# Delta attention in a two-layer decoder: one ScalarE table set for Exp and Ln, SiLU's set requested ahead of the gate, and a masked copy of the last level's queries

## The chip, the cores and the metric

The kernel runs as one program on one core of a Trainium2 chip. The metric is the device time of one execution in microseconds; the median of three runs before the change is 6961.89 us (6960.28 to 6986.48). Engine names below are those of the profile: PE is TensorE, PEld its weight loads, DVE is VectorE, ACT is ScalarE, POOL is GpSimd, SP is SyncE.

## The reference

The program is a decoder of two layers on x of 64 sequences x 64 tokens x 256 channels: attention, cross-attention and a mixture of experts, then delta attention, a second cross-attention and a second mixture. Only the delta attention (`_L1_attn_ref`) is touched. Cut to what matters, with 16 heads and 128 channels per head:

```python
q, k, v = (short_conv(x @ W.T, conv) for W, conv in ...)      # 4 causal taps, then SiLU
v_hat = einsum('bthk,vk->bthv', k, Wsv); e = v_hat - v
s = stack([sqrt(sum(e*e)), sum(abs(e)), 1 - cosine(v_hat, v)])  # three features of a token and head
beta = sigmoid(mlp_b(s)); amp = mlp_a(s)                        # mlp = silu(s @ W1.T + b1) @ W2.T + b2
g = -exp(A_log) * softplus(k / |k| * amp + dt_bias)
qn, kn = q / |q|, k / |k|
def step(S, (q_t, k_t, v_t, g_t, b_t)):
    S = S * exp(g_t)[..., None]
    delta = (v_t - k_t @ S) * b_t
    S = S + outer(k_t, delta)
    return S, (q_t * scale) @ S
o = rmsnorm(scan(step, ...)) * norm_w * sigmoid(x @ Wg1.T @ Wg2.T + bg2)
out = o @ Wo.T
```

## The kernel before

Six phases run one after the other; `delta_attention` (line 2061) is the fourth and takes more than half of the time. It cuts the work into 128 **units**: one head (16) by one group of 8 sequences, that is 512 tokens (8 groups). Channels lie on the 128 partitions and the 512 tokens in the free dimension.

A unit passes through six **stages** A to F, and one **step** of the program treats six units at once, one in each stage (`run_units`; the steady steps are a loop of two steps, one for each half of the double buffers). Each engine has its own list of calls per step (`tensor_step`, `vector_step`, `scalar_step`, `pool_step`), written out by hand; that list is the order in which the engine issues, and semaphores hold it to the other engines. There is no scheduler.

- Stage A: PE projects keys, values and queries (`projection`, L2857, order KEY, VALUE, QUERY); for each, ACT applies the first tap (`first_tap`, L2697) and DVE the other three (`taps`, L2484). KEY and VALUE share one PSUM bank, so PE starts VALUE once DVE has done the taps of KEY (`conv_ready`).
- Stage B: ACT applies SiLU to the three (`silu`, L2761); PE guesses the values (`value_guess`, L2862); DVE and ACT make products (`errors` L2491, L2492; `guess_squares` L2680 to L2684; `squares` L2766 to L2768), POOL one (L2398); PE adds them up over channels (`sums`, L2871), ACT copies the result (`sums_out`, L2703), PE turns it (L2878), ACT copies it (`turned_sums`, L2709), POOL computes the features (L2337 to L2362), PE turns them (L2883), and PE and ACT run the little MLP (`hidden_layer` L2888, `hidden` L2717 with SiLU, `second_layer` L2894, `beta_and_amp` L2723, L2724 with Tanh). POOL scales (`decay_scale`, L2370), PE spreads the rates over channels (`spread`, L2900).
- Stage C: the softplus and the decays. DVE makes z (L2496), ACT takes Abs, Exp, Relu and Ln (`decay_sizes` L2730, L2732; `decay_logs` L2737, L2738), DVE and POOL the rest of the logarithm's accuracy (L2500, L2502, L2388, L2393), ACT the last Exp into `d_pre` (`decays`, L2743). DVE then builds keys and queries for six **levels** (`level_keys`): level l joins neighbouring blocks of 2^l tokens into one of 2^(l+1). PE multiplies them (`level_product`, L2922) and DVE takes each result out of PSUM (`masked`, L2549 to L2558): a part for the keys, times a mask, and a part for the queries, copied into `d_QT`.
- Stage D: five rounds of PE product, ACT copy (`copy_t`, L2689), PE product, DVE subtraction and transpose (`next_w`, L2566, L2568) invert the triangle.
- Stage E: PE multiplies the inverse with the queries (L2954), ACT and DVE copy the halves (`inverse_out`, `d_mT`, L2748 and L2576), PE forms the outputs (`outputs`, L2961); ACT squares them (`squared`, L2753) and applies the gate's Tanh (`gate`, L2667), PE projects (`out_projection`). Stage F adds to x on POOL (L2308).

The mask of a level, `masks_i`, is one on the rows (keys) of the earlier half of a block and zero on the others. For levels 0 to 4 `masked` copies the queries under it; for level 5, the last, before the change, it copies all rows (L2558):

```python
nc.vector.copy_predicated(qdst, mi, src[:, :, 0]).then_inc(sems["filled"], 1)   # L2551, levels 0 to 4
nc.vector.tensor_copy(qdst, src[:, :, 0]).then_inc(sems["filled"], 1)           # L2558, level 5
```

ACT's functions come in table sets, one of which is active; where the next function is not in the active set, the build puts an ACT_TABLE_LOAD ahead of the ACTIVATE. In the steady step before there are four: ahead of Exp (L2732), of Ln (L2738), of the last Exp (L2743) and of the MLP's SiLU (L2717).

Of the kernel before, what the change touches and what calls it, by code (L numbers as in the profile page):

```python
# [2054 lines left out]
def wait_count(eng, sem, value):  # L2055

    if not isinstance(value, int) or value > 0:
        eng.wait_ge(sem, value)

def delta_attention(nc, x_sb, ident, w):
    with ExitStack() as ctx:
# [17 lines left out]
        masks_i = mem.sbuf("d_masks_i", [P, LEVELS, HALF], I32)  # L2080
# [80 lines left out]
        def nth(u, per, k):  # L2161

            return (u.n - 1) * per + k
# [34 lines left out]
        with nc.Block() as block:  # L2198
# [244 lines left out]
            def _(dve):  # L2443
# [87 lines left out]
                def masked(C, l):  # L2531
                    i, s = C.i, 2 ** l
                    dve.wait_ge(sems["level_ps"], nth(C, LEVELS, l // 2 * 2 + 2))
                    at = l % 2 * 4 * S
                    src = ps_level[l // 2 % 2][:, at:at + 4 * S].rearrange("p (j m n s) -> p j m n s", j=4, m=2, s=s)
                    shape = [P, 4, HALF // s, s]
                    ndst = (NT[:, l - 1, :, :] if l else N0[:, 1, :, :]).rearrange("p j (n two s) -> p j n two s", two=2, s=s)[:, :, :, 1, :]
                    qdst = QT[i][:, :, :].rearrange("p j (n two s) -> p j n two s", two=2, s=s)[:, :, :, 1, :]
                    if l > 0:
                        wait_count(dve, sems["t_ps"], nth(C, LEVELS - 1, l) - (LEVELS - 1))  # L2540
                    if l == 0:
                        wait_count(dve, sems["w_first"], C.n - 1)
                        dve.wait_ge(sems["mask_ready"], C.n)
                        dve.wait_ge(sems["diag_ready"], C.n)
                    else:
                        dve.wait_ge(sems["filled"], nth(C, LEVELS, l))
                    if l < LEVELS - 1:
                        by = mask_a[:, l, :, :].rearrange("p j (n s) -> p j n s", s=s)
                        nc.vector.tensor_tensor(ndst, src[:, :, 1], by, ALU.mult).then_inc(sems["masked"], 1)  # L2549
                        mi = masks_i[:, l, :].rearrange("p (n s) -> p n s", s=s).unsqueeze(1).to_broadcast(shape)  # L2550
                        nc.vector.copy_predicated(qdst, mi, src[:, :, 0]).then_inc(sems["filled"], 1)  # L2551
                        if l == 0:
                            dve.wait_ge(sems["masked"], nth(C, LEVELS, 1))
                            nc.vector.transpose(N0[:, 0, :, :].rearrange("p j n -> p (j n)"), N0[:, 1, :, :].rearrange("p j n -> p (j n)")).then_inc(sems["turned_first"], 1)
                    else:
                        by = small[i][:, S_A, :].unsqueeze(2).unsqueeze(3).to_broadcast(shape)
                        nc.vector.tensor_tensor(ndst, src[:, :, 1], by, ALU.mult).then_inc(sems["masked"], 1)
                        nc.vector.tensor_copy(qdst, src[:, :, 0]).then_inc(sems["filled"], 1)  # L2558

                def next_w(D_, l):  # L2560
                    i, s = D_.i, 2 ** l
# [27 lines left out]
                def vector_step(A, B, C, D, E, F):  # L2589
                    if D:  # L2590
                        masked(D, 5)
# [22 lines left out]
                    if C:  # L2614
                        level_keys(C, 4)
                        masked(C, 0)
                        masked(C, 1)
# [23 lines left out]
            def _(act):  # L2641
# [19 lines left out]
                    last.then_inc(sems["vT_ready"], 1)  # L2661

                def gate(E):
                    act.wait_ge(sems["gates_here"], E.n)
                    act.wait_ge(sems["gate_ps"], E.n)
                    wait_count(act, sems["oT_ready"], E.n - 1)
                    nc.scalar.activation(gt, ps_out, ACT.Tanh, scale=0.5, bias=head_e[E.i][:, GB:GB + 1]).then_inc(sems["gate_ready"], 1)  # L2667
# [58 lines left out]
                def decay_sizes(B):  # L2726
                    act.wait_ge(sems["decays_here"], B.n)
                    act.wait_ge(sems["z_ready"], B.n)
                    wait_count(act, sems["soft_ready"], nth(B, 3, 0))
                    nc.scalar.activation(u, z, ACT.Abs, bias=head_b[B.i][:, DT:DT + 1]).then_inc(sems["abs_ready"], 1)  # L2730
                    act.wait_ge(sems["abs_ready"], B.n)
                    nc.scalar.activation(u, u, ACT.Exp, scale=-1.0).then_inc(sems["u_ready"], 1)  # L2732

# [36 lines left out]
                def scalar_step(A, B, C, D, E, F):  # L2770
# [4 lines left out]
                    if C:  # L2775
                        decay_sizes(C)
# [16 lines left out]
                    if E:  # L2793
                        gate(E)
# [339 lines left out]
```

## Time and profile before

| | |
|---|---|
| median of three runs | 6961.89 us |
| the profiled execution, first to last instruction (its own time) | 6964.3 us |
| delta attention's steady steps, mean of 115 | 31.37 us a step |
| PE, DVE, ACT, POOL busy over the span | 83%, 73%, 54%, 45% |

The profile has one record per instruction. The busy time is the time in which an engine executes; "idle before" is the time just before an instruction in which its engine had nothing to run, with the engine whose result ended it. PEclk is TensorE's granted clock as a share of its full speed. The profile tells only of the span, so that is the profiled execution's own time; it lies 2.4 us above the median of the three runs. The step's mean is the distance between the first and the last of 116 like instructions, divided by 115.

### The profile page before, as it was taken

The page shows a single profiled execution, that of the slowest core. Times are in us where ns is not written, and L with a number is a line of the kernel's source. Part 1 is how long each engine was busy: PE and PEld are TensorE (multiplying, and loading weights), DVE is VectorE, ACT ScalarE, POOL GpSimd, SP SyncE. Part 2 cuts the span into 40 slices and gives each one's busy share as a digit, 9 for nine tenths or more (in the row PEclk, how much of TensorE's full clock was granted, in tenths as well). Part 3 has the DMA queues.
Part 4 walks back from the last instruction along what each step waited for, and adds up shares of the span by engine and source line. Part 5 has one row for each costly group of instructions (what it writes and reads, how often), then busy time and mean ns, then how long its engine had stood idle before and what let it go on. Part 6 is the DMA issues. An engine that isn't in the chain of part 4 may idle for free. (4 is left out here: it accounts for less than half of the span.)

```text
span 6964.3 us, 201035 instructions
## 1 busy us (share of the span) xinstructions
PE 5747.8 (83%) x68832; PEld 4031.1 (58%) x68833; DVE 5091.3 (73%) x11259; ACT 3753.1 (54%) x7483; POOL 3102.7 (45%) x5159
## 2 busy tenths in 40 slices
PE   5878999879377888888888888888888888688584
PEld 4757888645135555555555555655555555577342
DVE  6966777652357888888888888888888888655564
ACT  2324444302146767666666767676666767477121
POOL 2320000130336666666666666666666666400403
PEclk9989999889689999999999999999999999899697
DMA  1000000112300000000000000000000000001213
GB/s 34 0 17 6 5 5 5 43 49 81 86 18 15 13 16 16 13 16 13 16 13 16 13 16 15 14 16 13 16 13 16 13 16 14 10 13 35 100 63 102
DMA packets 137622, 172.75 MB, mean 25 GB/s; under 512 B 29104, under 2 KB 112144, under 8 KB 136720
## 3 DMA queue, kind: packets, MB, share of 16 engines
q1 hardware_dynamic: 125200, 137.43, 6.4%
q0 software_dynamic: 12288, 33.57, 1.5%
q8 instruction: 79, 1.29, 0.1%
q14 instruction: 55, 0.45, 0.0%
HBM read 128.74 MB, written 42.21 MB: 25 GB/s over the span
## 5 line engine op out<-in xcount | busy, mean ns | idle before, releaser
L2519 DVE TENSOR_TENSOR d_kq<-d_qkv,d_pre 128x512 f32<-128x512 f32 x768 | 567.0, 738 | 207.8 <-ACT d_pre L2743 207.8
L2484 DVE SCALAR_TENSOR_TENSOR d_y<-d_ps_kv,d_head,d_y 128x504 f32<-128x504 f32 (+2 forms) x768 | 561.8, 732 | 53.0 <-ACT d_y L2697 34.6
L2857 PE MATMUL d_ps_kv<-d_xnT,d_wqkv 128*128 (+1 forms) x1024 | 545.9, 659 | 38.4 <-issue 16.6
L1589 POOL MEMSET m_earlier<- 128x64 f32 x2 | 0.3, 152 | 1262.9 <-POOLq L3084 1262.9
L2945 PE MATMUL d_ps_tx<-d_T,d_W 64*64 64x64 f32 x10240 | 447.8, 228 | 107.1 <-ACT d_T L2689 107.1
L2945 PEld LDWEIGHTS d_ps_tx<-d_T,d_W 64*64 64x64 f32 x10240 | 365.9, 138 | 189.1 <-issue 160.1
L2935 PEld LDWEIGHTS d_ps_tx<-d_W,d_NT 64*64 64x64 f32 x10240 | 349.6, 134 | 208.5 <-issue 206.2
L2345 POOL TENSOR_TENSOR d_roots<-d_radicand,d_power 128x20 f32<-128x20 f32 x128 | 459.3, 3588 | 10.0
L2922 PE MATMUL d_ps_level<-d_kq,d_ks 128*64 128x64 f32 x10240 | 441.4, 229 | 0.7 <-ACT d_vT L2660 0.7
L2935 PE MATMUL d_ps_tx<-d_W,d_NT 64*64 64x64 f32 x10240 | 437.8, 225 | 2.7 <-DVE d_W L2566 2.7
L2689 ACT COPY d_T<-d_ps_tx 128x128 f32<-128x128 f32 x640 | 169.8, 265 | 458.3 <-PE d_ps_tx L2935 455.3
L1629 POOL DMA_INDIRECT m_xn<-m_rows_out,m_homes x128 | 121.3, 947 | 596.1 <-DMA m_rows_out<-m_ye 557.7
L2922 PEld LDWEIGHTS d_ps_level<-d_kq,d_ks 128*64 128x64 f32 x10240 | 352.8, 138 | 53.8 <-ACT d_vT L2660 0.8
L2337 POOL TENSOR_TENSOR d_radicand<-d_st,d_stat_eps 128x12 f32<-128x12 f32 x128 | 58.6, 458 | 729.0 <-ACT d_st L2709 729.0
L2566 DVE TENSOR_TENSOR d_W<-d_W,d_ps_tx 128x128 f32<-128x128 f32 x512 | 150.3, 293 | 266.6 <-PE d_ps_tx L2945 263.9
L2961 PE MATMUL d_ps_do<-d_mT,d_vT 128*128 128x128 f32 x1024 | 150.3, 292 | 206.2 <-ACT d_mT L2748 206.2
L2857 PEld LDWEIGHTS d_ps_kv<-d_xnT,d_wqkv 128*128 128x128 f32 x1024 | 187.5, 204 | 202.1 <-issue 172.6
L2528 DVE TENSOR_TENSOR d_pre<-d_pre 128x256 f32<-128x256 f32 x640 | 274.6, 429 | 24.0
L2484 DVE SCALAR_TENSOR_TENSOR d_y<-d_ps_q,d_head,d_y 128x504 f32<-128x504 f32 (+2 forms) x384 | 276.5, 720 | 17.8 <-ACT d_y L2697 8.7
L2871 PE MATMUL d_ps_m<-d_prods,d_pick 128*32 128x512 f32 x2048 | 248.0, 601 | 48.2 <-ACT d_prods L2768 28.8
L2713 ACT COPY d_featT<-d_ps_m 16x128 f32<-16x128 f32 x128 | 32.5, 254 | 468.4 <-PE d_ps_m L2883 468.4
L1983 PE MATMUL m_ps<-m_wgu,m_xgT 128*128 x576 | 253.7, 564 | 26.6 <-issue 13.2
(461 smaller groups left out, 16669.7 us busy)
## 6 DMA issues: line engine op xcount, KB each, us to landing
d_wqkv<-in_d_wqkv SPq DMA_DIRECT2D x128, 384.0 KB, 3.1
m_xg<-m_rows_in SPq DMA_DIRECT2D x144, 128.0 KB, 2.0
m_rows_out<-m_ye SPq DMA_DIRECT2D x144, 128.0 KB, 1.7
b_ctx<-in_ctx SPq DMA_DIRECT2D x64, 128.0 KB, 2.0
d_wg<-in_d_wg SPq DMA_DIRECT2D x128, 64.0 KB, 2.6
x_sb<-in_x SPq DMA_DIRECT2D x8, 512.0 KB, 7.5
m_wgu<-in_m_wgu SPq DMA_DIRECT2D x2, 2048.0 KB
out<-x_sb SPq DMA_DIRECT2D x8, 512.0 KB, 3.5
```

Of the source, the lines that this page charges most:

```text
L1983: last = nc.tensor.matmul(bank[2 + i][:, 0:F2], xgT[i][:, k, :], wgu[:, k, bass.ds(off, F2)], start=(k == 0), stop=(k == KT - 1))
L2345: nc.gpsimd.tensor_tensor(root[:, :, F_L2:F_L2 + 5], radicand[:, :, :], power[:, :, :], ALU.pow).then_inc(sems["feat_ready"], 1)
L2484: ins = nc.vector.scalar_tensor_tensor(out3, in3, head[A.i][:, tap:tap + 1], out3, ALU.mult, ALU.add)
L2519: nc.vector.tensor_tensor(dst, src, by, ALU.mult).then_inc(sems["kq_ready"], 1)
L2528: step(nc.vector.tensor_tensor(upper(pre[:, :], s), upper(pre[:, :], s), total, ALU.mult))
L2566: nc.vector.tensor_tensor(left, left, less.rearrange("p j (n s) -> p j n s", s=s), ALU.subtract).then_inc(sems["w_sub"], 1)
L2689: nc.scalar.copy(T[:, :, 0:HALF], ps_t.rearrange("p (j n) -> p j n", j=4)[:, :, 0:HALF]).then_inc(sems["t_ready"], 1)
L2857: last = nc.tensor.matmul(ps_qkv[j], wqkv[u.i][:, j, kt, :], xnT[:, kt, tokens(u)], start=(kt == 0), stop=(kt == KT - 1))
L2871: last = nc.tensor.matmul(ps_m[c * COLS:(c + 1) * COLS, :], pick[:, 1 - r:1 - r + COLS], prods[:, m, :], start=(r == 0), stop=(r == 1), ti ...
L2922: last = nc.tensor.matmul(ps_level[l // 2 % 2][rows, at:at + S], stationary[:, b * S:(b + 1) * S], kq[:, l, :, b, :], start=True, stop=True)
L2935: last = nc.tensor.matmul(ps_t[rows, j * S:(j + 1) * S], NT[rows, l - 1, j, :], lower_first(W[i][rows, 0, j, :], 2 ** l), start=True, stop ...
L2945: last = nc.tensor.matmul(ps_x[rows, j * S:(j + 1) * S], W[i][rows, 1, j, :], T[rows, j, :], start=True, stop=True)
```

## The change

Three edits, all in `delta_attention`:

```diff
                     else:
                         by = small[i][:, S_A, :].unsqueeze(2).unsqueeze(3).to_broadcast(shape)
                         nc.vector.tensor_tensor(ndst, src[:, :, 1], by, ALU.mult).then_inc(sems["masked"], 1)
-                        nc.vector.tensor_copy(qdst, src[:, :, 0]).then_inc(sems["filled"], 1)
+                        mi = masks_i[:, l, :].rearrange("p (n s) -> p n s", s=s).unsqueeze(1).to_broadcast(shape)
+                        nc.vector.copy_predicated(qdst, mi, src[:, :, 0]).then_inc(sems["filled"], 1)
...
                 def gate(E):
+                    nc.scalar.preload_act_table_set("silu_and_others")
                     act.wait_ge(sems["gates_here"], E.n)
...
                     nc.scalar.activation(u, z, ACT.Abs, bias=head_b[B.i][:, DT:DT + 1]).then_inc(sems["abs_ready"], 1)
+                    nc.scalar.preload_act_table_set("natural_log_exp_and_others")
                     act.wait_ge(sems["abs_ready"], B.n)
                     nc.scalar.activation(u, u, ACT.Exp, scale=-1.0).then_inc(sems["u_ready"], 1)
```

The first makes the last level copy its queries under its mask, as the other levels do: rows whose mask is zero keep what the levels before have written. The second and third ask for a table set by name.
ACT, the steady step from Abs to the copy of `d_mT` (`d_u` and `d_z` are the softplus's work tiles, `d_y` the taps, `d_lnu` the logarithm). Before:

```order
L2730 ACTIVATE d_u<-d_z,d_head_b 128x512
L2732 ACT_TABLE_LOAD
L2732 ACTIVATE d_u<-d_u 128x512
L2693 REGISTER_ALU
L2058 REGISTER_ALU
L2695 REGISTER_ALU
L2697 ACTIVATE d_y<-d_ps_kv,d_head 128x512
L2737 ACTIVATE d_z<-d_z,d_head_b 128x512
L2738 ACT_TABLE_LOAD
L2738 ACTIVATE d_lnu<-d_u 128x512
L2746 REGISTER_ALU
L2748 COPY d_mT<-d_ps_do 64x4x64
```

Now, the same place:

```order
L2732 ACTIVATE d_u<-d_z,d_head_b 128x512
L2733 ACT_TABLE_LOAD
L2735 ACTIVATE d_u<-d_u 128x512
L2695 REGISTER_ALU
L2058 REGISTER_ALU
L2697 REGISTER_ALU
L2699 ACTIVATE d_y<-d_ps_kv,d_head 128x512
L2740 ACTIVATE d_z<-d_z,d_head_b 128x512
L2741 ACTIVATE d_lnu<-d_u 128x512
L2751 REGISTER_ALU
L2751 COPY d_mT<-d_ps_do 64x4x64
```

The load ahead of Exp stays where it was; the one between Relu and Ln is gone.

ACT, the steady step from the squared outputs to the copy of the sums (`d_pre` are the decays, `d_prods` the products, `d_gt` the gate, `d_sumsT` the sums). Before:

```order
L2753 ACTIVATE d_sq<-d_ps_do 128x512
L2741 REGISTER_ALU
L2058 REGISTER_ALU
L2743 ACT_TABLE_LOAD
L2743 ACTIVATE d_pre<-d_lnu,d_head_b 128x512
L2766 ACTIVATE d_prods<-d_qkv 128x512
L2767 ACTIVATE d_prods<-d_qkv 128x512
L2768 ACTIVATE d_prods<-d_qkv 128x512
L2667 ACTIVATE d_gt<-d_ps_out,d_head_e 128x512
L2703 COPY d_sumsT<-d_ps_m 128x512
```

Now, the same place:

```order
L2756 ACTIVATE d_sq<-d_ps_do 128x512
L2744 REGISTER_ALU
L2058 REGISTER_ALU
L2746 ACTIVATE d_pre<-d_lnu,d_head_b 128x512
L2769 ACTIVATE d_prods<-d_qkv 128x512
L2770 ACTIVATE d_prods<-d_qkv 128x512
L2771 ACTIVATE d_prods<-d_qkv 128x512
L2665 ACT_TABLE_LOAD
L2669 ACTIVATE d_gt<-d_ps_out,d_head_e 128x512
L2705 COPY d_sumsT<-d_ps_m 128x512
```

A load has moved from ahead of the decays, the key squares and the other products to behind them, ahead of the gate.

ACT, the steady step at the MLP (`d_hidT` is its hidden layer). Before:

```order
L2697 ACTIVATE d_y<-d_ps_q,d_head 128x512
L2717 ACT_TABLE_LOAD
L2717 ACTIVATE d_hidT<-d_ps_m 128x256
L2671 REGISTER_ALU
L2674 ACTIVATE d_sq<-d_ps_out,d_so 128x256 x2
L2723 ACTIVATE d_beta<-d_ps_m,d_mlpb 128x4
L2724 ACTIVATE d_amp<-d_ps_m,d_mlpb 128x4
```

Now, the same place:

```order
L2699 ACTIVATE d_y<-d_ps_q,d_head 128x512
L2719 ACTIVATE d_hidT<-d_ps_m 128x256
L2673 REGISTER_ALU
L2676 ACTIVATE d_sq<-d_ps_out,d_so 128x256 x2
L2725 ACTIVATE d_beta<-d_ps_m,d_mlpb 128x4
L2726 ACTIVATE d_amp<-d_ps_m,d_mlpb 128x4
```

The load ahead of the MLP's SiLU is gone. A steady step has two loads now where it had four; no other engine's instructions change but the last level's copy on DVE.

## Rows read from the trace of the kernel before

**Rows 1.** The page's busy times in us (share of the span, instructions).

```profile
PE 5747.8 (83%) x68832; PEld 4031.1 (58%) x68833; DVE 5091.3 (73%) x11259; ACT 3753.1 (54%) x7483; POOL 3102.7 (45%) x5159
```

**Rows 2.** Busy time by stretch: PE, PEld, DVE, ACT, POOL, then PEclk, DMA.

```profile
2250.00:5900.00 3650.00, 3237.72 (x40647) 2137.34 (x40648) 3037.02 (x6989) 2509.80 (x4999) 2427.28 (x4303) 0.99 0.05 15
4063.76:4094.80 31.04, 27.49 (x349) 18.20 (x350) 25.68 (x61) 21.57 (x44) 20.47 (x37) 1.00 0.05 15
4031.69:4063.76 32.07, 28.89 (x350) 19.45 (x350) 26.15 (x61) 21.73 (x44) 21.08 (x38) 0.95 0.05 14
6000.00:6964.00 964.00, 662.19 (x7828) 488.22 (x7823) 541.46 (x1393) 379.24 (x713) 168.96 (x192) 0.84 0.18 58
```

**Rows 3.** Line L2732 in 2250 to 5900 us: ns min/median/max, first and last start.

```profile
L2732 ACT ACT_TABLE_LOAD  x116: 1283/1283/1283, 2269.9 to 5877.6; - x116
```

**Rows 4.** Waits of 2250 to 5900 us: total us, times, longest us.

```profile
PE d_ps_do L2961 <- ACT d_mT L2748: 192.2, 116, 1.7
PE d_ps_tx L2945 <- ACT d_T L2689: 96.2, 234, 0.5
PE d_ps_m L2894 <- ACT d_hidT L2717: 34.6, 116, 0.3
```

**Rows 5.** PE's timeline, one step: start us, duration us [idle before].

```profile
4069.62 1.93 PE L2871 MATMUL d_ps_m<-d_prods,d_pick 128*32 128x512 f32 x16 [0.49 <-issue]
...
4081.72 0.27 PE L2883 MATMUL d_ps_m<-ident,d_roots 128*16 128x128 f32 x1
...
4083.17 0.68 PE L2945 MATMUL d_ps_tx<-d_T,d_W 64*64 64x64 f32 x16
4083.78 0.69 PE L2922 MATMUL d_ps_level<-d_kq,d_ks 128*64 128x64 f32 x16
4084.76 0.61 PE L2894 MATMUL d_ps_m<-d_mlp,d_hidT 128*128 128x4 f32 x4 [0.30 <-ACT d_hidT L2717]
...
4089.37 1.02 PE L2862 MATMUL d_ps_q<-d_qkv,d_wsv 128*128 128x512 f32 x2
...
4094.80 1.13 PE L2961 MATMUL d_ps_do<-d_mT,d_vT 128*128 128x128 f32 x8 [1.54 <-ACT d_mT L2748]
...
4096.47 1.99 PE L2857 MATMUL d_ps_kv<-d_xnT,d_wqkv 128*128 x4
4098.30 1.88 PE L2857 MATMUL d_ps_q<-d_xnT,d_wqkv 128*128 x4
4100.62 1.92 PE L2871 MATMUL d_ps_m<-d_prods,d_pick 128*32 128x512 f32 x16 [0.44 <-ACT d_prods L2768]
```

**Rows 6.** ACT's timeline in the same step.

```profile
4091.62 0.71 ACT L2737 ACTIVATE d_z<-d_z,d_head_b 128x512 f32<-128x512 f32 x1
4092.34 1.28 ACT L2738 ACT_TABLE_LOAD   x1
4093.64 0.63 ACT L2738 ACTIVATE d_lnu<-d_u 128x512 f32<-128x512 f32 x1
4094.29 0.37 ACT L2748 COPY d_mT<-d_ps_do 64x256 f32<-64x256 f32 x1
...
4098.28 0.72 ACT L2743 ACTIVATE d_pre<-d_lnu,d_head_b 128x512 f32<-128x512 f32 x1
...
4100.47 0.67 ACT L2667 ACTIVATE d_gt<-d_ps_out,d_head_e 128x512 f32<-128x512 f32 x1
```

**Rows 7.** DVE's timeline in the same step.

```profile
4090.52 0.69 DVE L2491 TENSOR_TENSOR d_prods<-d_ps_q,d_qkv 128x512 f32<-128x512 f32 x1 [0.64 <-PE d_ps_q L2862]
...
4093.11 2.27 DVE L2484 SCALAR_TENSOR_TENSOR d_y<-d_ps_kv,d_head,d_y 128x504 f32<-128x504 f32 x3
```

**Rows 8.** POOL's timeline in the same step.

```profile
4094.84 1.27 POOL L2393 TENSOR_TENSOR d_lnu<-d_lnu,d_sumsT 128x512 f32<-128x512 f32 x1 [0.20 <-POOL d_sumsT L2388]
```

**Rows 9.** The copies of the queries on DVE: ns min/median/max, first and last start.

```profile
L2551 DVE COPY_PREDICATED d_QT<-d_masks_i,d_ps_level x640: 274/291/436, 2014.9 to 6034.2; 128x128 f32<-128x128 int32 x160
L2558 DVE COPY d_QT<-d_ps_level x128: 278/280/293, 2029.4 to 6034.8; 128x128 f32<-128x128 f32 x128
```

## Prediction

> **What bounds the kernel now.** The page's busy times come first: no engine is full, PE is nearest with 83%, and ACT, on which the table loads run, has 54% [rows 1]. That is a mean over six phases; the change touches one. So the busy times of the steady stretch come next: in 2250 to 5900 us PE is busy for 3237.72 of 3650 us, DVE for 3037.02, ACT for 2509.80, at a granted clock of 0.99 [rows 2]. 116 loads of line L2732 span 3607.7 us there, which is 31.37 us a step [rows 3]. PE idles some 3.5 us of that, so the question is which engine makes it wait. The view of waits says: the longest is for ACT's copy of `d_mT`, 192.2 us in 116 steps or 1.66 us a step, then `d_T` with 0.83, then the MLP's hidden layer with 0.30 [rows 4]. An engine that is idle for a third of the time thus ends PE's longest wait. The timelines of one undisturbed step show how: ACT reaches the copy at 4094.29 us, after a chain with a table load in it at 4092.34, and PE, idle for 1.54 us, starts the outputs at 4094.80 [rows 5, 6]. I measure the step from the start of `sums` to the next start, 4069.62 to 4100.62: 31.00 us.
>
> From `sums` on there is a second chain that PE can't shorten: copy, turn, copy, POOL's features, and only then the turned features at 4081.72, 12.10 us later [rows 5]. No table load lies in it, so I keep these 12.10 us and follow the rest of the step, 4081.72 to 4100.62.
>
> **The load ahead of the MLP's SiLU goes.** A load is 1.283 us in each of its 116 records [rows 3]; the loads of the other three lines have the same length. PE waited here for 0.30 us by its own row. Groups on PE overlap by 0.07 (4083.17 + 0.68 against 4083.78), so after the level product PE could go on at 4083.78 + 0.69 - 0.07 = 4084.40 instead of 4084.76: 0.36 us [rows 5]. The hidden layer itself comes 1.28 earlier, so what is late next is PE's own order. Up to the guess of the values all is PE's work in order or a round trip that starts from it, so the guess comes at 4089.01 instead of 4089.37 and ends at 4090.03.
>
> **DVE behind the guess.** `errors` waits for the guess for 0.64 us, so it follows the whole 0.36 [rows 7]. From 4090.52 to the end of the taps of KEY, 4093.11 + 2.27 = 4095.38, I take DVE's list as it stands, as dense work: the end moves to 4095.02.
>
> **The load ahead of Ln goes.** The copy of `d_mT` comes 4093.64 - 4092.34 = 1.30 earlier by the load, and 0.36 by what is before it: it starts at 4092.63 and ends at 4093.00 [rows 6]. PE is through with its earlier work at 4094.80 - 1.54 - 0.36 = 4092.90. With a signal's way of 0.13 (the guess ends at 4090.39, DVE starts at 4090.52 [rows 5, 7]) the outputs start near 4093.1, 1.7 earlier, and the wait is all but gone. But VALUE, two groups on, now meets another: it needs KEY's PSUM bank, free at 4095.02 + 0.13 = 4095.15, where PE would be ready at 4096.47 - 1.7 = 4094.77. So VALUE is 1.32 earlier, not 1.7, and DVE's taps end PE's wait there (before, they were done 1.09 us ahead).
>
> **The load ahead of the decays moves behind the squares.** PE waited 0.44 us for the squares at `sums` [rows 5]. ACT's `d_pre` now waits for POOL's `d_lnu` alone, which ended at 4096.11 and comes 0.36 earlier, at 4095.75 [rows 8]; `d_pre` starts up to 2.5 us before its 4098.28, and the squares that follow it are done near 4098.1 (the gate behind them starts at 4100.47) [rows 6]. VALUE and QUERY take 4098.30 + 1.88 - 0.07 - 4096.47 = 3.64 [rows 5], so `sums` starts at 4095.15 + 3.64 = 4098.79, with the squares in time. The gate now has a load ahead: 4098.1 + 1.30 + 0.67 = 4100.07. Behind it on ACT stands the copy of the sums, which heads the 12.10 us chain; it needs the end of `sums`, 4098.79 + 1.92 = 4100.71. The load is hidden by 0.64 us. If that cover goes, each 0.1 us costs 0.1 us a step.
>
> **The load ahead of Exp stays**, the same length in the same place, with the other set. **The masked copy**: L2551 does this with the same size for the other levels in 0.274 to 0.436 us, median 0.291; the plain copy takes 0.280 [rows 9]. Its bounds are -0.01 and +0.16 a step, or up to 20 us in all. I take the median, 0.01, since the long ones go with blocks of one and two tokens; and DVE still has 0.64 - 0.36 = 0.28 of idle behind it, so 0.
>
> **Sum.** The step goes from 31.00 to 4098.79 - 4069.62 = 29.17, that is -1.83. The mean step is 0.37 above 31.00. Part of this is steps like 4031.69 to 4063.76: 32.07 us at a mean clock of 0.95 against 31.04 at 1.00 [rows 2]; their slow stretch, at 1.2 GHz, begins after the idle time ahead of the outputs. Without that idle time they should get rarer; I count half of the 0.37, between nothing and all. So 2.01 us a step. 128 units through six stages have stages A to E all full in 124 steps: 249 us. The fill and the drain I leave at zero. The profiled execution would take 6964.3 - 249 = 6715; it lies 2.4 above the median of the runs, so 6713.
>
> **A dearer switch.** The gate's load could cost more than its row, since an engine must run empty before a table changes. By the rows it doesn't: Relu ends at 4092.33, the load starts at 4092.34, ends at 4093.62, and Ln starts at 4093.64 [rows 6]. As an outer bound I take twice a load, 2.57: the gate ends at 4101.34, 0.63 after the sums, which then hold up the whole chain. 1.38 us a step remain: 171 us, 6791.
> The Trainium skill, "ScalarE: Activation LUTs", section "What ACT_TABLE_LOAD costs", gives 1283 ns, as the trace has it, but adds a drain of some 1380 ns, 2.66 us for a switch. The trace shows no such drain on either side of the load. By the page's figure, as an estimate, the gate would end near 4101.4 and this case would hold.
>
> **Rivals.**
> - The dearer switch: 6791. The rows speak against it, but ACT's cover of 0.64 us is small, and any other lateness of ACT there acts in the same way.
> - DVE doesn't hold VALUE, and the longer steps vanish: 0.38 and 0.37 instead of 0.18, so 1.83 + 0.38 + 0.37 = 2.58 a step, 320 us, 6642. Against it: the taps are 2.27 us long and DVE has little idle time ahead of them. For it: half of the 0.37 is my choice, and all of it may go.
> - No change, 6962: the loads would only fill ACT's idle time. The waits for `d_mT` and the hidden layer, 1.96 us a step together, speak against it, and the order of the instructions shows two loads less.
> - Slower, by the clock: the denser PE is granted less. PE is busy 27.49 us in the step at 1.00; at 0.84, the clock of the stretch after 6000 us, that is 32.7, and the step 1.3 longer than 31.37: 6962 + 161 = 7123. It decides from a mean clock of 27.49 / 31.37 = 0.88 downwards. Against it: the steady stretch has the densest PE and 0.99, and the low clock stands where PE is idle (662.19 of 964 us busy after 6000) [rows 2].
>
> **How the numbers follow.** My forecast has a chance of 0.70, the dearer switch 0.13, DVE not holding VALUE 0.10, no change 0.04, slower by the clock 0.03. The range goes from the denser case, 6642, to beyond the dearer switch with the masked copy's 20 us, 6811: 6640 to 6815. A measurement here can't tell less than 0.5%, 35 us, from no change. Faster by more than that: 0.93; within: 0.04; slower: 0.03.
>
> **What would show it.** Right, if the changed kernel has 2 loads a step; if PE's wait for `d_mT` falls from 1.66 us to 0.2 or less and its wait for the hidden layer to nothing; if VALUE (L2857) waits for DVE's taps, 0.3 to 0.5 us; if `sums` no longer waits for the squares; and if 12.1 us from `sums` to the turned features stay. Wrong, if ACT's copy of the sums starts after the gate without idle time, if the step stays above 30 us, if POOL's chain ends PE's longest wait, or if the clock in 2250 to 5700 us falls under 0.95.

## The result and the profile after

The changed kernel takes 6879.02 us (median of four executions, 6875.08 to 6887.13) against 6965.24 for the kernel before, timed beside it: a ratio of 0.9874, with a 95% interval of 0.9860 to 0.9887. It is faster, by 86 us and not by the 249 of the forecast, and lies above the range. The profiled execution took 6875.08 us, its span is 6873.0.

The busy time of each engine over the span, as a share of it, and its instructions, after [rows 1]:

```profile
PE 5762.3 (84%) x68832; PEld 4049.6 (59%) x68833; DVE 5305.5 (77%) x11259; ACT 3432.0 (50%) x7230; POOL 3231.6 (47%) x5159
```

ACT has lost 321.1 us, as two loads fewer in each of 128 steps should make it lose (2 x 128 x 1.283 = 328). But DVE has gained 214.2 us with the same number of instructions. One copy on it was changed, and that is not it, as the next rows show. POOL, on which nothing was changed, has gained 128.9.

The loads that are left on ACT (instructions | total us, mean ns | share), then the masked copy (ns min/median/max), after [rows 3, 9]:

```profile
L2733 ACT ACT_TABLE_LOAD x128 | 164.2, 1283 | 2.3
L2665 ACT ACT_TABLE_LOAD x128 | 164.2, 1283 | 2.3
L2559 DVE COPY_PREDICATED d_QT<-d_masks_i,d_ps_level x128: 286/290/298, 2030.5 to 5933.6; 128x128 f32<-128x128 int32 x128
```

Two loads a step, of the old length; the copy takes 0.290 us for 0.280.

The waits of PE in 2250 to 5900 us, after [rows 4]:

```profile
PE d_ps_out L2986 <- DVE d_oT L2588: 146.1, 120, 1.3
PE d_ps_tx L2948 <- ACT d_T L2691: 98.6, 240, 0.5
PE d_ps_do L2964 <- ACT d_mT L2751: 21.5, 73, 0.3
...
PE d_ps_kv L2860 <- DVE d_y L2484: 16.7, 59, 0.3
```

The wait for `d_mT` is down from 1.66 us a step to 21.5 / 120 = 0.18, the one for the MLP's hidden layer is gone, and VALUE waits for DVE's taps in half of the steps. In the place of these stands a wait that the kernel before does not have: `out_projection` (L2986) for DVE's gated outputs `d_oT`, 1.22 us in every step.

That wait in PE's timeline, one step from `sums` to the next `sums` (start us, duration us, [idle before]), after [rows 5]:

```profile
4053.36 1.93 PE L2874 MATMUL d_ps_m<-d_prods,d_pick 128*32 128x512 f32 x16
...
4061.51 1.13 PE L2986 MATMUL d_ps_out<-d_wo,d_oT 128*128 x4 [1.21 <-DVE d_oT L2588]
...
4066.60 0.28 PE L2886 MATMUL d_ps_m<-ident,d_roots 128*16 128x128 f32 x1
...
4073.70 1.02 PE L2865 MATMUL d_ps_q<-d_qkv,d_wsv 128*128 128x512 f32 x2
...
4077.91 1.13 PE L2964 MATMUL d_ps_do<-d_mT,d_vT 128*128 128x128 f32 x8 [0.32 <-ACT d_mT L2751]
...
4081.49 1.88 PE L2860 MATMUL d_ps_q<-d_xnT,d_wqkv 128*128 x4
```

From `sums` to the turned features it is now 4066.60 - 4053.36 = 13.24 us, where it was 12.10. What follows is shorter than before.

Why DVE is late is seen by laying its timeline beside POOL's. DVE, the same step, after:

```profile
4051.35 1.44 DVE L2519 TENSOR_TENSOR d_kq<-d_qkv,d_pre 128x512 f32<-128x512 f32 x1 [1.00 <-ACT d_pre L2746]
4052.72 0.83 DVE L2524 TENSOR_TENSOR d_suf<-d_suf,d_pre 128x256 f32<-128x256 f32 x1
4053.59 1.40 DVE L2528 TENSOR_TENSOR d_pre<-d_pre 128x256 f32<-128x256 f32 x1
...
4055.36 0.68 DVE L2519 TENSOR_TENSOR d_kq<-d_qkv,d_pre 128x512 f32<-128x512 f32 x1
4055.96 0.42 DVE L2524 TENSOR_TENSOR d_suf<-d_suf,d_pre 128x256 f32<-128x256 f32 x1
4056.41 0.43 DVE L2528 TENSOR_TENSOR d_pre<-d_pre 128x256 f32<-128x256 f32 x1
...
4060.52 0.68 DVE L2588 SCALAR_TENSOR_TENSOR d_oT<-d_gt,d_ps_do 128x512 f32<-128x512 f32 x1
```

POOL, the same stretch, after:

```profile
4050.96 1.29 POOL L2398 TENSOR_TENSOR d_prods<-d_qkv 128x512 f32<-128x512 f32 x1
4052.20 1.07 POOL L2301 TENSOR_TENSOR d_QT<-d_QT,d_small 128x256 f32<-128x256 f32 x1
4053.23 1.46 POOL L2308 TENSOR_TENSOR x_sb<-x_sb,d_oT 128x512 f32 x1
```

Level 0's three operations take 1.44, 0.83 and 1.40 us; the same three of the next level, with POOL idle from 4054.69, take 0.68, 0.42 and 0.43. The ends alternate: POOL's product ends at 4052.25, DVE's first operation 0.54 later; POOL's scaled queries at 4053.27, DVE's second 0.28 later; POOL's addition at 4054.69, DVE's third 0.30 later. POOL pays too: its scaled queries take 1.07 us.

The kernel before, POOL at that place, then DVE, shows the same order of work with another overlap:

```profile
4065.32 1.27 POOL L2398 TENSOR_TENSOR d_prods<-d_qkv 128x512 f32<-128x512 f32 x1
4066.55 0.61 POOL L2301 TENSOR_TENSOR d_QT<-d_QT,d_small 128x256 f32<-128x256 f32 x1
4067.12 1.27 POOL L2308 TENSOR_TENSOR x_sb<-x_sb,d_oT 128x512 f32 x1
```

```profile
4068.05 0.90 DVE L2519 TENSOR_TENSOR d_kq<-d_qkv,d_pre 128x512 f32<-128x512 f32 x1 [1.73 <-ACT d_pre L2743]
4068.87 0.41 DVE L2524 TENSOR_TENSOR d_suf<-d_suf,d_pre 128x256 f32<-128x256 f32 x1
```

Before, the decays came so late that POOL's list was nearly through (4068.39) when DVE began: only the first operation met it. Now the decays follow POOL's `d_lnu` at once. From the start of POOL's `d_lnu` to the start of level 0 it was 4.5 us, it is 2.2 (medians over the steps at full clock), so the product, the scaled queries and the addition, which follow `d_lnu` on POOL, now stand beside level 0. The gated outputs end 7.83 us after the start of `sums`, where it was 6.35 to 6.62.

The steady stretch as a whole, and one of the longer steps (us, then busy PE, PEld, DVE, ACT, POOL, granted clock, DMA share, GB/s), after [rows 2]:

```profile
2250.00:5900.00 3650.00, 3326.59 (x41727) 2205.18 (x41728) 3316.58 (x7165) 2271.87 (x4891) 2616.59 (x4419) 0.98 0.05 15
...
3990.40:3998.50 8.10, 6.61 (x109) 4.49 (x108) 7.87 (x17) 4.13 (x10) 4.86 (x8) 1.00 0.21 57
3998.50:4006.00 7.50, 6.96 (x59) 5.08 (x61) 6.29 (x16) 0.27 (x1) 6.05 (x12) 0.54 0.00 0
4006.00:4014.00 8.00, 7.82 (x114) 5.75 (x115) 5.90 (x16) 6.05 (x16) 3.42 (x12) 1.00 0.00 0
```

In this step the clock is at its lower level, 1.2 GHz, for most of the 7.5 us that begin as PE comes out of the wait for `d_oT` (1.19 us, 3998.59).

By parts of the step, in us: medians over undisturbed steps, that is steps at full clock, of the shorter of two kinds (the forecast's column is its own sum; the last is the best version, below):

| from - to | before | forecast | after | ACT takes over |
|---|---|---|---|---|
| `sums` - turned features | 12.10 | 12.10 | 13.22 | 12.16 |
| turned features - guess | 7.64 | 7.28 | 7.09 | 7.09 |
| guess - outputs | 5.45 | 4.11 | 4.21 | 4.21 |
| outputs - QUERY | 3.49 | 3.87 | 3.59 | 3.59 |
| QUERY - next `sums` | 2.32 | 1.81 | 1.81 | 1.81 |
| undisturbed step | 31.00 | 29.17 | 29.92 | 28.86 |
| the longer kind at full clock | 31.27 | not forecast | 30.20 | 29.07 |
| steps with a stretch at 1.2 GHz | 26 of 116 | not forecast | 30 of 117 | 0 of 117 |
| mean step | 31.37 | 29.36 | 30.55 | 28.97 |

There are two kinds because the steps alternate between the two halves of the double buffers; the shorter is that of one half before and of the other after. At full clock the mean of the two kinds is 31.14 us before, 30.06 after and 28.97 in the best version. What the mean step has above that is the lower clock: 0.23 us before, 0.50 after, nothing in the best version. So the steps with a low stretch cost more than before, not less.

The mean step is 0.82 us shorter. From the first `sums` to the last the profiled execution is 102.2 us shorter (4004.8 to 3902.6), but the stretch behind the last one, nearly all of it phases that the edit does not touch, is 9.9 us longer (981.0 to 990.9), at a granted clock of 0.83 for 0.84, and the one ahead of the first 1.0. That leaves the 91 us between the two profiled spans; the medians differ by 86.

### The profile page after: what moved, and what is told of

Read it like the earlier page. It is cut to its first block and busy times, and to the rows that moved or that the text cites. A ratio compares the mean times of both kernels' runs of the same rounds, so it can differ in the third digit from the quotient of the medians.

```text
span 6873.0 us, 200795 instructions
## 1 busy us (share of the span) xinstructions
PE 5762.3 (84%) x68832; PEld 4049.6 (59%) x68833; DVE 5305.5 (77%) x11259; ACT 3432.0 (50%) x7230; POOL 3231.6 (47%) x5159
## 5 line engine op out<-in xcount | busy, mean ns | idle before, releaser
L2519 DVE TENSOR_TENSOR d_kq<-d_qkv,d_pre 128x512 f32<-128x512 f32 x768 | 625.7, 815 | 113.1 <-ACT d_pre L2746 113.1
L2860 PE MATMUL d_ps_kv<-d_xnT,d_wqkv 128*128 (+1 forms) x1024 | 516.7, 628 | 58.6 <-DVE d_y L2484 32.9
L2345 POOL TENSOR_TENSOR d_roots<-d_radicand,d_power 128x20 f32<-128x20 f32 x128 | 465.6, 3638 | 10.0
L2938 PE MATMUL d_ps_tx<-d_W,d_NT 64*64 64x64 f32 x10240 | 451.6, 229 | 2.7 <-DVE d_W L2567 2.7
L2528 DVE TENSOR_TENSOR d_pre<-d_pre 128x256 f32<-128x256 f32 x640 | 395.3, 618 | 24.0
L2524 DVE TENSOR_TENSOR d_suf<-d_suf,d_pre 128x256 f32<-128x256 f32 x640 | 323.5, 505 | 0.0
L2986 PE MATMUL d_ps_out<-d_wo,d_oT 128*128 (+1 forms) x512 | 171.1, 465 | 154.2 <-DVE d_oT L2588 154.2
L2515 DVE TENSOR_TENSOR d_ks<-d_qkv,d_suf 128x256 f32<-128x256 f32 x640 | 261.9, 409 | 9.8
L2388 POOL TENSOR_TENSOR d_sumsT<-d_sumsT,d_z 128x512 f32<-128x512 f32 x128 | 163.5, 1278 | 196.6 <-DVE d_sumsT L2502 196.6
```

Of the source, the lines that this page charges most:

```text
L2345: nc.gpsimd.tensor_tensor(root[:, :, F_L2:F_L2 + 5], radicand[:, :, :], power[:, :, :], ALU.pow).then_inc(sems["feat_ready"], 1)
L2515: nc.vector.tensor_tensor(lower(ks[:, l - 1, :], s), lower(qkv[i][:, KEY, :], s), lower(suf[:, :], s), ALU.mult).then_inc(sems["ks_ready"], 1)
L2519: nc.vector.tensor_tensor(dst, src, by, ALU.mult).then_inc(sems["kq_ready"], 1)
L2524: step(nc.vector.tensor_tensor(lower(suf[:, :], s), lower(suf[:, :], s), total, ALU.mult))
L2528: step(nc.vector.tensor_tensor(upper(pre[:, :], s), upper(pre[:, :], s), total, ALU.mult))
L2860: last = nc.tensor.matmul(ps_qkv[j], wqkv[u.i][:, j, kt, :], xnT[:, kt, tokens(u)], start=(kt == 0), stop=(kt == KT - 1))
```

## The experiments

My theory after the result: earlier decays put DVE's level 0 beside POOL's operations; each holds up the other, the gated outputs come late, PE waits. The first rival was the only instruction of DVE that was changed, the masked copy; the second was DVE's list itself, since `gated` stands behind level 3.

**The plain copy back.** The last level's queries copied as before, the two requests kept.

```diff
-                        nc.vector.copy_predicated(qdst, mi, src[:, :, 0]).then_inc(sems["filled"], 1)
+                        nc.vector.tensor_copy(qdst, src[:, :, 0]).then_inc(sems["filled"], 1)
```

> The changed kernel with the last level's copy plain again; only the table sets are changed. It gives the masked copy's price. My theory of the lost gain (DVE's first level works beside POOL and is slowed; PE then waits for the gated outputs) has no part in the copy: 6879 us, within 15, and the same wait of PE for d_oT, about 1.2 us a step. The rival that the masked copy makes DVE late, by its outer bound of 0.16 us a step, expects 6859 us and a shorter wait.

Measured: 6878.59 us, 0.9865 (0.9849 to 0.9882); 13.22 us to the turned features and 29.94 us a step, as in the changed kernel. The copy costs nothing that shows in the time, and the slow rows are not its doing.

**The gate earlier in DVE's list.** `gated` behind level 1 instead of level 3.

```diff
                         level_keys(C, 1)
+                    if E:
+                        gated(E)
+                    if C:
                         level_keys(C, 2)
...
                         level_keys(C, 3)
-                    if E:
-                        gated(E)
```

> The changed kernel with DVE's gated outputs (L2588) taken two levels earlier in its list, behind level 1 and not behind level 3. Theory A (DVE's first level runs beside POOL, is slowed by some 2.3 us, and so hands over d_oT late): DVE's slow rows stay (key and query product of level 0 about 1.4 us, suffix product 0.83, prefix product 1.4), PE's wait for d_oT (1.2 us a step) goes, sums to turned features comes back from 13.3 to 12.1 us, the clean step falls from 29.93 to about 28.8 and the longer steps that start at this wait go as well: 6700 us, 6660 to 6750. Rival B (the load ahead of the gate makes the gate late and with it everything behind): the gate's end sets d_oT, so an earlier place in DVE's list only makes DVE wait: 6879 us or more. Rival C (POOL's features are what became longer): the wait for d_oT goes but 13.3 us stay: 6879 us.

Measured: 6828.67 us, 0.9792 (0.9776 to 0.9808), a miss by 130 us. The wait for `d_oT` is gone, but the step to the turned features only falls to 13.12. PE's waits in 2250 to 5850 us:

```profile
PE d_ps_tx L2949 <- ACT d_T L2692: 97.2, 238, 0.4
PE d_ps_m L2887 <- POOL d_roots L2357: 91.2, 119, 0.8
```

The next wait, 0.77 us a step, is for POOL's features. So rival C has half of its sign: the wait for `d_oT` goes and the long stretch to the turned features stays. Level 0 still takes 1.48, 0.83 and 1.40 us, and DVE's later levels now meet POOL's features. Their first operation on POOL, with DVE's operation beside it:

```profile
4004.56 0.71 POOL L2337 TENSOR_TENSOR d_radicand<-d_st,d_stat_eps 128x12 f32<-128x12 f32 x1 [3.05 <-ACT d_st L2712]
```

```profile
4004.51 0.69 DVE L2519 TENSOR_TENSOR d_kq<-d_qkv,d_pre 128x512 f32<-128x512 f32 x1
```

It takes 0.71 us in this step, 0.23 to 0.28 in the changed kernel (medians), and the features' power (L2345) starts 7.05 us after `sums` (6.57 in the changed kernel, 6.34 before). Moving the one that is waited for does not undo the collision.

**POOL's work moved.** The second addition to x goes behind the first, the scaling of the queries behind the features.

```diff
                         added(F, 0)
+                        added(F, 1)
...
-                    if D:
-                        scaled_queries(D)
-                    if F:
-                        added(F, 1)
                     if B:
                         features(B, E)
...
+                    if D:
+                        scaled_queries(D)
```

> The changed kernel with two of POOL's operations taken out of the stretch in which DVE builds its first level: the second addition to x goes behind the first, the scaling of the queries behind the features. Only POOL's own product is left beside DVE. Theory A: level 0's suffix and prefix products come back to 0.42 us from 0.83 and 1.40, the key and query product to some 1.2, the gated outputs come 1.3 to 1.6 us earlier, PE's wait for d_oT falls to 0.3 us or less: clean step 28.8 to 29.2, 6690 to 6780 us. Rival B: nothing changes, 6879 us. Rival D (these rows are long for a reason in DVE's own data or in ACT or PE working at the same time): DVE's rows stay at 1.4, 0.83 and 1.4 us, 6879 us.

Measured: 6807.13 us, 0.9759 (0.9743 to 0.9775). Level 0's second and third operations are back at 0.41 and 0.43, the first stays at 1.48 beside POOL's product, and `sums` to the turned features is 12.19. But the rest of the step is 17.66 instead of 16.70. DVE's timeline, then POOL's, in one step:

```profile
4007.35 0.41 DVE L2499 TENSOR_SCALAR d_sumsT<-d_u 128x512 f32<-128x512 f32 x1
4007.80 1.65 DVE L2501 TENSOR_TENSOR d_sumsT<-d_u,d_sumsT 128x512 f32<-128x512 f32 x1
4009.37 2.26 DVE L2483 SCALAR_TENSOR_TENSOR d_y<-d_ps_kv,d_head,d_y 128x504 f32<-128x504 f32 x3
...
4014.68 0.42 DVE L2523 TENSOR_TENSOR d_suf<-d_suf,d_pre 128x256 f32<-128x256 f32 x1
4015.13 0.43 DVE L2527 TENSOR_TENSOR d_pre<-d_pre 128x256 f32<-128x256 f32 x1
```

```profile
4005.94 1.28 POOL L2308 TENSOR_TENSOR x_sb<-x_sb,d_sq 128x512 f32 x1
4007.16 1.73 POOL L2308 TENSOR_TENSOR x_sb<-x_sb,d_oT 128x512 f32 x1
```

The moved addition (4007.16 to 4008.89) meets another operation of DVE with two inputs in SBUF, L2501, which takes 1.65 us for 0.69. It stands ahead of the taps, and VALUE now waits for these for 132.2 us in 118 steps, 1.12 a step. The collision went from one place to another.

**Both.** The two edits above together.

```diff
                         level_keys(C, 1)
+                    if E:
+                        gated(E)
...
                         added(F, 0)
+                        added(F, 1)
```

> Both of the above: the gated outputs early on DVE and POOL's two operations moved. Theory A: they take away the same wait by two ways, so the gains don't add: 6660 to 6720 us, at most 30 us under the better of the two. If they add (some 350 us under the changed kernel), the wait for d_oT was not the one thing that both remove.

Measured: 6858.39 us, 0.9838 (0.9821 to 0.9854), a miss: worse than either alone. The turned features come at 12.65, the rest takes 17.65. PE has the waits of both: 0.62 us a step for POOL's features, as with the earlier gate, and 1.11 for the taps, as with POOL's work moved.

**Another order on POOL.** The first addition heads the list, the second takes its place, POOL's own product comes ahead of its own scores, the scaling last.

```diff
                 def pool_step(A, B, C, D, E, F):
+                    if F:
+                        added(F, 0)
...
-                        added(F, 0)
+                        added(F, 1)
...
                     if B:
                         own_product(B)
+                    if C:
+                        own_scores(C)
```

> The changed kernel with POOL's list in another order: the first addition to x heads the step, where POOL waits for the MLP; the second takes the place of the first; POOL's own product goes ahead of the own scores; the scaling of the queries goes behind the features. In the run that moved two operations, DVE's level 0 got its normal rows back, but one operation then stood beside DVE's u - rest (L2502), which took 1.65 us and not 0.69 and held up VALUE by 1.1 us a step. Theory A (an operation of DVE with two SBUF inputs beside one of POOL is slowed): now nothing large of POOL stands beside level 0 or beside L2502: L2502 0.69 us, key and query product of level 0 0.9 to 1.0, sums to turned features 12.2 us and turned features to sums 16.7, clean step 28.9 and the whole 6690 us, 6660 to 6730. Rival E (DVE's list is simply full, so what leaves one place shows up in another): the step stays at 29.8 and the whole at 6800.

Measured: 6761.14 us, 0.9696 (0.9683 to 0.9709), better, and still a miss by 70. `sums` to the turned features is 12.15, with level 0 at 0.86 or 0.94 (the two kinds of steps), 0.84 and 0.43: the half-size second one now stands beside the own scores. The rest of the step is 17.39 us, for 16.70 in the changed kernel. Waits of POOL and PE in 2250 to 5750 us:

```profile
POOL x_sb L2308 <- ACT d_sq L2677: 154.6, 118, 1.3
...
PE d_ps_m L2904 <- POOL d_zs L2370: 101.7, 118, 0.9
```

The addition at the head of POOL's list waits 1.31 us a step for ACT, all of POOL's rates queue behind it, and PE waits 0.86 us a step for them.

**The same order with the old table sets.** That edit on the kernel before.

```diff
                 def pool_step(A, B, C, D, E, F):
+                    if F:
+                        added(F, 0)
```

> The kernel before the change with the same new order of POOL's list; table loads as before. Theory A: in the kernel before, DVE's level 0 began as POOL's large operations ended, so there was next to nothing to gain: within 0.5% of before, 6940 to 6990 us, its PE still waits for d_mT 1.6 us a step. If instead POOL's order is worth the same by itself (some 190 us), the collision was there before the change and the change did not cause it.

Measured: 7118.84 us, 1.0208 (1.0192 to 1.0224), a miss. The same two waits are there, larger: PE's for the rates is 179.0 us in 116 steps, 1.54 a step. Four loads make ACT's result later, and the head of POOL's list waits for it. So this run doesn't price POOL's order without the collision; the two runs on the old table sets below were made for that.

**Without the gate's request.** The set with Exp and Ln stays, SiLU's is loaded where SiLU comes, that is three loads a step.

```diff
-                    nc.scalar.preload_act_table_set("silu_and_others")
```

> The changed kernel without the request ahead of the gate: the step has three loads (Exp, Tanh, the MLP's SiLU), since the gate's Tanh then asks for a set of its own. It prices the load ahead of the MLP's SiLU alone. My prediction's step gave 0.36 us a step for it, 45 us in all: 6925 us, 6900 to 6940. If DVE's collision takes up what is earlier there, it costs nothing: 6879 us.

Measured: 6892.4 us, 0.9883 (0.9868 to 0.9898). The undisturbed step is 30.31, that is 0.39 above the changed kernel's 29.92, against the 0.36 worked out for SiLU's load; PE waits for the hidden layer again (35.3 us in 117 steps). The total differs by only 13 us, since this kernel has fewer steps with a stretch at the lower clock (11 of 117, for 30).

**POOL's moves on the kernel before.** The third experiment's edit, with the old sets.

```diff
                         added(F, 0)
+                        added(F, 1)
```

> The kernel before with the two operations of POOL moved as in the run that gave the changed kernel 1.1% more: the second addition to x behind the first, the scaling of the queries behind the features, and nothing at the head of the step that could hold up the MLP's rates. Theory A: before the change level 0 starts as POOL's operations end, so moving them frees little; u - rest gets its collision (1.6 us), but VALUE is 1.09 us behind its taps there: within 0.5% of before, 6940 to 6990 us. If the moves are worth 70 us or more here too, the collision cost as much before the change as after it.

Measured: 6970.09 us, 0.9996 (0.9987 to 1.0006): as expected, nothing. Here too level 0's first operation is back at 0.69 us, and `u - rest` takes 1.65, but neither shows in the time. In the old schedule moving POOL's work is worth nothing; it is worth 72 us by the medians where DVE's level 0 has come forward.

**ACT takes two of POOL's jobs.** POOL's additions stand together as above and its scaling goes last; the scaled masks and the own scores leave POOL's list for ACT's, behind its second `copy_t`, four ACTIVATEs each.

```diff
-                    if C:
-                        scaled_masks(C)
...
-                        own_scores(C)
...
+                def own_scores(u):
+                    wait_count(act, sems["m_ps"], u.n - 2)
+                    act.wait_ge(sems["sums_ready"], u.n)
+                    for j in range(4):
+                        last = nc.scalar.activation(QT[u.i][:, j, :], diag[:, :], ACT.Copy, scale=st[u.i][:, j, 0, QK:QK + 1])
+                    last.then_inc(sems["diag_ready"], 1)
...
                         copy_t(D, 2)
+                    if C:
+                        scaled_masks(C)
+                        own_scores(C)
```

> The changed kernel with POOL's two operations moved as above and two more taken off POOL: the scaled masks and the own scores are made by ACT, behind its second copy of T, where it has idle time since the loads went. POOL is then through with the additions to x before DVE's u - rest, and only its own product stands near level 0. Theory A: L2502 0.69 us, level 0 at 0.9, 0.42 and 0.43 us, sums to turned features 12.2 us, turned features to sums 16.7 to 16.9, clean step 28.9 to 29.1, the whole 6690 us, 6660 to 6730. Rival E (DVE's list is full, or another chain holds the step at 29.6 as in the run with POOL's new order): 6760 or more.

Measured: 6673.36 us, 0.9570 (0.9557 to 0.9583). It beats both kernels. DVE's level 0 in one step, and PE's waits in 2250 to 5600 us:

```profile
4006.99 0.85 DVE L2515 TENSOR_TENSOR d_kq<-d_qkv,d_pre 128x512 f32<-128x512 f32 x1 [1.02 <-ACT d_pre L2756]
4007.76 0.43 DVE L2520 TENSOR_TENSOR d_suf<-d_suf,d_pre 128x256 f32<-128x256 f32 x1
4008.22 0.43 DVE L2524 TENSOR_TENSOR d_pre<-d_pre 128x256 f32<-128x256 f32 x1
```

```profile
PE d_ps_tx L2962 <- ACT d_T L2701: 95.2, 231, 0.5
PE d_ps_m L2917 <- POOL d_zs L2370: 20.8, 116, 0.2
PE d_ps_do L2978 <- ACT d_mT L2761: 18.7, 58, 0.3
PE d_ps_kv L2874 <- DVE d_y L2480: 17.4, 58, 0.3
```

Level 0 starts as early as in the changed kernel and takes about what it took before. No wait for `d_oT`, none for the features, and VALUE's is no longer than after the change. The table above has its step: 28.86, mean 28.97.

**The same with the old sets.** Both requests left out, four loads again.

```diff
-                    nc.scalar.preload_act_table_set("silu_and_others")
...
-                    nc.scalar.preload_act_table_set("natural_log_exp_and_others")
```

> The fastest kernel so far (POOL's operations moved, masks and own scores on ACT) without the two requests for table sets: four loads a step, as before the change. Theory A: the table sets are worth here what the working of the prediction gave them, since nothing of POOL stands beside DVE's level 0 in either: 6930 to 6990 us, within 0.7% of before, and the two requests 290 us or so on top. If the moves alone bring 100 us or more (under 6870), they and not the table sets made most of the fastest kernel's gain.

Measured: 6964.06 us, 0.9987 (0.9975 to 0.9999). The moves alone are worth 0.1%, so the requests on top of them are worth 0.9570 / 0.9987 = 0.958, 291 us by the medians. A step is 31.36 with the old sets and 28.97 with the new ones: 2.39 us, where the forecast said 2.01.

## Why the prediction was wrong

- **"No table load lies in it, so I keep these 12.10 us"**: this step failed. It looked for ACT's loads in that part and not for what the earlier decays move into it. It is 13.22 us, 1.12 more a step by the table (1.14 in one half of the double buffers, 0.90 in the other, where it was 12.32 before). The forecast itself said that `d_pre` starts up to 2.5 us earlier, and had POOL's product, scaling and addition at hand in the trace, next to DVE's level 0. It did not ask what stands beside DVE at the new time, and took DVE's rows as fixed: 0.91, 0.41, 0.43 before, 1.48, 0.83, 1.40 after (medians). With POOL's work out of the way, 12.16 (ACT takes over), so the working held otherwise.
- **"I count half of the 0.37"**: the second term that was off, in its make-up too. Only 0.23 of the 0.37 came with the lower clock; the rest is the other half's longer step, which stays. The clock's part went to 0.50 instead of falling: the low stretches now follow the new wait. In the best version, without that wait, no step has one. Idle time alone doesn't set it: with POOL's work moved PE waits 1.12 us a step for the taps, and no step has a low stretch either. What brings the lower level on is left open.
- **SiLU's load, 0.36**: right, 0.39 by the run without the gate's request. Turned features to guess gained 0.55 by the table, but the shorter steps are of one half before and of the other after; half by half it gained 0.33 and 0.36.
- **Ln's load**: right. Guess to outputs fell by 1.24 by the table, by 1.45 and 1.42 in the two halves, for a forecast of 1.34, and the wait for `d_mT` fell to 0.18.
- **DVE's taps hold VALUE**: half right. PE waits there for 0.28 us in 59 steps of some 120, those of one half, for 0.3 to 0.5 in each; outputs to QUERY rose by 0.36 there and by 0.09 in the other half, where 0.38 was counted. This and the line on Ln are most of why the part after the turned features gained 1.93 and 2.25, on the mean 2.09, and not 1.83.
- **The load ahead of the gate is hidden**: right. The gate starts 0.77 us after `sums` and takes 0.69, the copy of the sums starts at 1.99: 0.53 of slack for a forecast of 0.64. The dearer switch did not occur.
- **The masked copy at nothing**: right, by the run with the plain copy.

By the sum, as means of both halves: -2.09 behind the turned features, +1.02 ahead of them and +0.27 by the clock make -0.80 us a step, within rounding the 0.82 measured, for a forecast of -2.01. The whole gain of the loads is there; over half was given back in places that the edit does not touch.

None of the rivals had the mechanism. Of the signs of being wrong one came: the mean step, 30.55 us, stays above 30. "POOL's chain ends PE's longest wait" named the right engine in the wrong part: it is DVE's chain, held up by POOL.

The Trainium skill, "SBUF — State Buffer", section "Who interferes with whom", says that a DVE instruction with two SBUF inputs contends with a GpSimd instruction that reads SBUF; it calls the port pair that they share an exclusive lock and says that the issue order decides who blocks. The rows agree: 1.44, 0.83 and 1.40 us beside POOL for 0.68, 0.42 and 0.43 without it, each ending 0.28 to 0.54 after POOL's. It also says that a DVE instruction with at most one SBUF input, outside the 2-port modes, does not contend. DVE's taps agree: those of 496 columns take 0.734 us with and without POOL's work beside them. No run settles it for L2499, one input: it takes 0.41 us beside POOL's moved addition, but that addition takes 1.73 us for 1.27 there.

## What to carry to other kernels

When a change makes an instruction start earlier, look up in the trace what the other engines run at its new time, and not only what it waits for: here DVE's operations with two SBUF inputs and POOL's took turns, which in the old schedule cost one operation 0.22 us in one half's steps and 0.46 in the other's. If an expected gain appears in the part that was edited but not in the total, compare the duration of the same instructions row by row before and after: where durations grow without an edit, look for the engine that runs beside them. A median over "undisturbed" steps can also hide that steps come in two kinds; compare like with like. Moving the colliding work within its own engine's list may only find the next collision; giving it to the engine that the change has relieved (ACT, 54% busy before) recovered all of it here.

## What the runs showed of the hardware

- POOL and DVE hold each other up where both read SBUF and DVE has two inputs there. DVE's 128x512 operations took 0.68 to 0.69 us alone and 1.43 to 1.65 where POOL's stood in front of them (0.86 to 0.94 where only the end of one did); POOL's 128x256 took 0.61 alone, 1.07 beside DVE, and its 128x512 addition 1.46 to 1.73 for 1.27.
- DVE's taps, which read PSUM, one tile in SBUF and a value per partition, are not held up: in the changed kernel one of 496 columns took 0.734 us in the 40 cases with no work on POOL beside it and 0.734 in the 126 that lay wholly beside one of POOL's longer operations, one of 488 columns 0.726 in 73 and 123 such cases (medians).
- A table load takes 1.283 us on ACT. What it costs the step depends on its place: nothing where it is hidden (the gate's), 0.39 us for SiLU's, and some 1.4 us for Ln's, by which guess to outputs is shorter after the change and in the run without the gate's request alike.
- A masked copy of 128x128 out of PSUM costs 0.290 us, a plain one 0.280.
